# Decoder layer: cross-attention buffers laid out apart from self attention, three query projections and the mask moved ahead of its last output

## The chip, the cores and the metric

The kernel runs on one core of a Trainium2 chip. The metric is device time in microseconds. Before the change three runs gave 862.97, 862.95 and 861.61, median 862.95. Engines are named as in the profile: PE (TensorE, matmul), PEld (its weight loads), DVE (VectorE), ACT (ScalarE), POOL (GpSimd), SP (SyncE, which issues DMAs here).

## The reference

One pre-norm decoder layer over x of 8 x 128 x 512 (8 batch rows, 128 tokens, width 512), all in float32:

```
x = x + self_attention(layernorm(x))        # 32 heads of 16, 8 key heads, rotary, causal
x = x + cross_attention(layernorm(x), ctx)  # 32 heads of 128, 8 key heads, rotary by position, masked
x = x + experts(layernorm(x))               # 64 experts, softmax, top 8, weighted biases
```

In the cross attention each key head is shared by 4 query heads. Queries and keys are multiplied by rotary tables, scores are masked by `mask_BxSxS2_ik0`, and softmax and values follow.

## The kernel before

Every engine has a program written out by hand, and the order in the program is the order in which the engine works. Engines meet only at semaphores (`wait_ge`). Float32 products are made of fp32r matmuls in three terms (high by low, high by high, low by high): `product3`, lines 1191 to 1193. So each operand is split into a high part, copied by ACT, and a low part, subtracted by DVE or POOL.

**Self attention.** Rows r = 0 to 7 (batch rows), each with 8 slots u (4 heads each). In a slot PE transposes the softmax weights of u (`transpose_probs`, L1199), does some side work (`fill`), multiplies weights by values ("AV", L1313), and makes the scores two slots ahead (`scores`). DVE masks scores and finds maxima (`mask_scores`, L811), ACT takes exponentials (L535), DVE inverts the sums (L819), POOL multiplies (L394). Side work is the next row's projections, and keys and values of the cross attention, which go to DRAM. After slot 7 comes the row's output product (L1327, "output projection" below), which DVE adds to X (L895); `x1_ready` counts these adds.

**The last row (r = 7)** has no next row to prepare. Its side work is for the cross attention: DVE normalises finished rows b (`norm2`, L801), PE transposes them (`turn_xn2`, L1179), ACT and DVE split them into `xn2T_h` and `xn2T_l` (L673, L834). Row 5 is transposed in slot 7, row 6 right behind it, row 7 only after the last output. Rotary tables are transposed too (L1369).

**The lead-in.** The cross attention is 8 groups g of 8 slots b. A group's queries are 8 *pieces* m (4 heads by 2 halves of the tokens): 12 matmuls of 128x512 (`make_piece`), three DVE operations (`rotate_piece`, L1004 to L1006), one POOL sum into Q (`rotary_sum`, L468). Pieces 0 to 6 of group 0 (LEAD = 7) are made before the group loop, with the first two sets of scores (`cross_scores`, L1410). From then on a piece is made in each slot. Pieces alternate between PSUM banks 0 and 1, which the scores of self attention also use; a piece waits until DVE has rotated the piece before the last in that bank.

All of the lead-in waits for `x1_ready` of row 7: its buffers share their memory with those of self attention. So do the mask's DMA (which lands in `probsT`, used by self attention), the key loads and the value loads.

Of the kernel before, what the change touches and what calls it, by code (L numbers as in the profile page):

```python
# [7 lines left out]
F32R = mybir.dt.float32r  # L8
I32 = mybir.dt.int32
U32 = mybir.dt.uint32  # L10
ALU = mybir.AluOpType
# [3 lines left out]
P = 128  # L15
# [23 lines left out]
def decoder(nc, x, ctx, pos, mask, wq_s, wk_s, wv_s, wo_s, wq_x, wk_x, wv_x, wo_x,  # L39
# [4 lines left out]
    with ExitStack() as whole:  # L44
# [68 lines left out]
        vx = one("vx", [P, NG * XD])  # L113
        qT_h, qT_l = one("qT_h", [P, GH, P], F32R), one("qT_l", [P, GH, P], F32R)
        kT_h, kT_l = one("kT_h", [P, P], F32R), one("kT_l", [P, P])
        kTz_h, kTz_l = one("kTz_h", [P, NG, P], F32R), one("kTz_l", [P, NG, P], F32R)
        vz = one("vz", [P, 2 * VHALF])
        atT = one("atT", [P, GH, P])
# [12 lines left out]
        xn2 = two("xn2", [P, 2, E])  # L131
        table = two("table", [P, 2, NB * P])
        cosT, sinT = table[:, 0, :], table[:, 1, :]

        k_g = two("k_g", [P, 2, NB * P])
        v_in = two("v_in", [P, NB, XD])
        v_h, v_l = two("v_h", [P, 2, NB, XD], F32R), two("v_l", [P, 2, NB, XD], F32R)
        pT_h, pT_l = two("pT_h", [P, UH, P], F32R), two("pT_l", [P, UH, P], F32R)
        wo_h, wo_l = two("wo_h", [P, 2, GH, E], F32R), two("wo_l", [P, 2, GH, E], F32R)
        Q = two("Q", [P, GH, NB * P])  # L140
        ra = two("ra", [P, 2, HALF_TOK])
        rb = two("rb", [P, 2, HALF_TOK])

        maski = probsT[:].rearrange("p i h q -> p (i h q)").bitcast(I32).rearrange("p (b k) -> p b k", b=NB)
        bias = two("bias", [P, NB, P])
        oT_h, oT_l = two("oT_h", [P, GH, P], F32R), two("oT_l", [P, GH, P], F32R)
# [36 lines left out]
        mask_in, ffn_in, stored, kv_stored = sem("mask_in"), sem("ffn_in"), sem("stored"), sem("kv_stored")  # L183
        eps_set, stats_done, aggr_done, mv_done = sem("eps_set"), sem("stats_done"), sem("aggr_done"), sem("mv_done")
# [97 lines left out]
        def _(sp):  # L282
# [35 lines left out]
            def row_stores(r, last):  # L318
                if not last:
# [6 lines left out]
                    .then_inc(kv_stored, 16)  # L326
                sp.wait_ge(vx_ready, ONE + 2 * r + 2)
                sp.dma_start(v_dram[r], vx[:]).then_inc(kv_stored, 16)

            for r in range(NB - 1):  # L330
                row_stores(r, False)
            row_stores(NB - 1, True)

            sp.wait_ge(x1_ready, ONE + NB)
            sp.wait_ge(kv_stored, STORE_ONE + 32 * NB)
            sp.dma_start(maski, mask.rearrange("b q k -> q b k")).then_inc(mask_in, 16)
            sp.dma_start(k_g[:, 0, :], k_dram[0]).then_inc(kv_in, 16)
            sp.dma_start(v_in[:], v_dram[:, :, 0:XD].rearrange("b k d -> k b d")).then_inc(kv_in, 16)
# [36 lines left out]
        def _(pool):  # L375
# [80 lines left out]

            for u in range(1, NU):
                self_slot(NB - 1, u, True)
                if u in (3, 4, 5, 6):
                    split_low(0, 0, u - 3)  # L460


            pool.wait_ge(x1_ready, ONE + NB)

            def rotary_sum(m, half, head, i):

                pool.wait_ge(rope_ab, ONE + m + 1)
                nc.gpsimd.tensor_tensor(Q[:, head, half * HALF_TOK:(half + 1) * HALF_TOK], ra[:, i], rb[:, i],  # L468
                                        ALU.add).then_inc(q_ready, 1)

            for m in range(LEAD):
# [38 lines left out]
        def _(act):  # L510
# [186 lines left out]
            load_table(ACT.Exp)  # L697

            act.wait_ge(x1_ready, ONE + NB)
            act.wait_ge(kv_stored, STORE_ONE + 32 * NB)  # L700
# [4 lines left out]
            for u in range(GH + 2, 8):  # L705
                split_high(0, 0, u, True)
            for u in range(2):
                exponentials(u, CROSS0 + u, CROSS0 + u - 1)
# [67 lines left out]
        def _(dve):  # L776
# [204 lines left out]
            for u in range(1, NU):  # L981
                self_slot(NB - 1, u, True)
                if u == 1:

                    dve.wait_ge(qr_ready, ONE + NB)
                    dve.wait_ge(kx_ps, ONE + 2 * NB)
                    invert_spread(2, 0, NB - 1)
                    norm2(0)
                if u in TURN_ROW:
                    norm2(TURN_ROW[u] + 1)  # L990
                    low_xn2T(TURN_ROW[u])
            low_xn2T(6)
            add_attention(NB - 1)
            dve.wait_ge(kv_stored, STORE_ONE + 32 * NB)
            dve.wait_ge(tab_ready, NB // 2)

# [10 lines left out]

            def values_low(g, i):
# [4 lines left out]
            for m in range(LEAD):  # L1013
                rotate_piece(m, PIECES[m][0], m % 2, max(m - 1, 0))
                if m == 1:
                    invert_spread(3, NB - 1, NB)
                    norm2(NB - 1)
                    low_xn2T(NB - 1)
                if m == 3:
                    values_low(0, 0)  # L1020
                if m == 0:
                    dve.wait_ge(mask_in, 16)
                    nc.vector.tensor_scalar(bias[:], maski, 0.0, NEG, ALU.is_equal, ALU.mult).then_inc(bias_ready, 1)
                    dve.wait_ge(bias_ready, 1)
                if m in (4, 5):
                    u = m - 4
                    mask_scores(u, CROSS0 + u, CROSS0 + u - 1, bank[2 + u], bias[:, u, :], CROSS_SCALE)
                    invert_sums(u, CROSS0 + u)

# [142 lines left out]
        def _(pe):  # L1172
# [96 lines left out]

            def self_slot(r, u, last, fill=None):  # L1270
# [102 lines left out]
            def last_row_fill(u):  # L1373
                if u in TURN_ROW:
                    turn_xn2(TURN_ROW[u])
                if u in TABLE_ROWS:
                    if u == 6:
                        pe.wait_ge(kxT_ready, ONE + 2 * NB)
                    turn_tables(*TABLE_ROWS[u])
                if u == 7:  # L1380
                    pe.wait_ge(vx_ready, ONE + 2 * NB)
                    turn_xn2(6)

            for u in range(1, NU):
                self_slot(NB - 1, u, True, last_row_fill)


            pe.wait_ge(x1_ready, ONE + NB)
            pe.wait_ge(tab_ready, NB // 2)
            pe.wait_ge(xn2T_ls, NB // 2)  # L1390

            def make_piece(m, g, half, head, i, rotated, part=range(EC)):


                pe.wait_ge(ring_l, ONE + g * 8 + head + 1)
                pe.wait_ge(rope_ab, ONE + rotated)
                t = slice(half * HALF_TOK, (half + 1) * HALF_TOK)
                last = product3(bank[i][:], [(wq_h[:, head, c, :], wq_l[:, head, c, :], xn2T_h[:, c, t],
                                              xn2T_l[:, c, t]) for c in part],
                                first=(part[0] == 0), final=(part[-1] == EC - 1))  # L1400
                if part[-1] == EC - 1:
                    last.then_inc(qp_done, 1)

            def cross_scores(n, g, b, i):

                pe.wait_ge(masked, ONE + 2 * n - 2)
                pe.wait_ge(kv_in, 32 * (g + 1))
                pe.wait_ge(q_ready, ONE + g * 8 + (b // 4) * 4 + 4)
                for h in range(GH):
                    last = nc.tensor.matmul(bank[2 + b % 2][:, h * P:(h + 1) * P], Q[:, h, b * P:(b + 1) * P],  # L1410
                                            k_g[:, i, b * P:(b + 1) * P], start=True, stop=True)
                last.then_inc(s_ready, 1)

            for m in range(LEAD):
                if m == 3:
                    turn_xn2(NB - 1)
                if m == GH:

                    pe.wait_ge(xn2T_ls, NB)
                make_piece(m, 0, *PIECES[m], m % 2, max(m - 1, 0))  # L1420
                if m in (4, 5):
                    cross_scores(CROSS0 + m - 4, 0, m - 4, 0)
# [166 lines left out]
```

## Time and profile before

| | us |
|---|---|
| median of 3 runs | 862.95 (861.61 to 862.97) |
| the profiled execution: its time | 863.7 |
| the profiled execution: span, first to last instruction | 861.9 |
| last slot of self attention, output, lead-in, first slot | about 331 to 372 |

The profiled execution is 0.75 us above the median. Between its span and its time lie 1.8 us. The span begins at 0 in all rows. A timeline row reads: start, duration, engine, line, operation, output<-inputs, count, and in brackets how long the engine idled before it and who ended that. A row with a count over 1 is merged: its duration runs from the first start to the last end.

### The profile page before, as it was taken

How to read it: one execution, taken by the hardware profiler on the slowest of the kernel's cores; microseconds unless marked ns; L12 is line 12 of the kernel's file. 1: busy time of each engine (PE TensorE's matmuls, PEld its weight loads, DVE VectorE, ACT ScalarE, POOL GpSimd, SP SyncE). 2: the span in 40 equal slices, each digit the busy share in tenths (PEclk: the TensorE clock that was granted, in tenths of full speed). 3: DMA queues.
4: the chain of work that ended last, by engine and by line, in shares of the span. 5: the costliest groups of instructions: out<-in, count | busy, mean ns of one | idle time of the engine just before them, and what ended most of it. 6: DMA issues, size and time to landing. Idle time of an engine off the chain costs nothing.

```text
span 861.9 us, 14722 instructions
## 1 busy us (share of the span) xinstructions
PE 805.3 (93%) x4440; PEld 630.9 (73%) x4440; DVE 574.7 (67%) x2002; ACT 432.1 (50%) x1451; POOL 394.1 (46%) x438
## 2 busy tenths in 40 slices
PE   3599999999999988899999999999999999999997
PEld 2376666757666566678888888888888888888773
DVE  5756564655655564777677777677776676677787
ACT  2665656556565676344444444444444444444642
POOL 6644433434444343555555445455554454554200
PEclk9699999999999999999999999999999999999998
DMA  9621011010110103331211211211210212100002
GB/s 308 178 59 62 28 36 62 2 62 1 62 50 13 50 1 101 95 99 38 69 55 37 76 36 37 87 37 38 86 38 28 84 38 86 38 12 14 2 1 98
DMA packets 49373, 49.63 MB, mean 58 GB/s; under 512 B 2672, under 2 KB 37632, under 8 KB 49296
## 3 DMA queue, kind: packets, MB, share of 16 engines
q1 hardware_dynamic: 48784, 47.56, 18.0%
q0 software_dynamic: 512, 1.14, 0.4%
q8 instruction: 37, 0.61, 0.3%
q14 instruction: 40, 0.33, 0.1%
HBM read 38.20 MB, written 10.49 MB: 56 GB/s over the span
## 4 chain that ended last, share of the span: by engine, by line
PE 82%; DVE 8%; issue 3%; ACT 3%; POOL 2%; DMA 1%; SPq 1%; ACTq 0%; DVEq 0%
PE bank L1191 13%; PE bank L1193 11%; PE bank L1192 11%; PE bank L1470 7%; PE bank L1474 7%; PE bank L1471 7%; PE bank L1410 6%; PE bank L1199 6%; PE bank L1327 3%; PE bank L1313 2%; PE bank L1179 2%; DVE kTz_l L886 2%; PE bank L1503 2%; PE bank L1501 2%; PE bank L1500 2%
## 5 line engine op out<-in xcount | busy, mean ns | idle before, releaser
L394 POOL TENSOR_TENSOR probs<-exps,rsums 128x256 f32<-128x256 f32 x256 | 162.2, 645 | 188.2 <-DVE rsums L819 183.3
L535 ACT ACTIVATE exps<-neg_scores,neg_max 128x128 f32<-128x128 f32 x512 | 199.2, 394 | 14.5 <-DVE neg_max L811 14.4
L1191 PE MATMUL bank<-xn2T_l,wq_h 128*128 128x512 f32 x256 | 105.4, 412 | 1.5 <-DVE X L895 0.8
L732 ACT CAST pT_h<-bank 128x512 fp32r<-128x512 f32 x64 | 37.4, 584 | 136.8 <-PE bank L1199 136.8
L1470 PE MATMUL bank<-wo_l,oT_h 128*128 128x512 f32 x256 | 100.4, 392 | 0.3 <-issue 0.3
L1193 PE MATMUL bank<-xn2T_h,wq_l 128*128 128x512 f32 x256 | 100.2, 391 | 0.0
L1192 PE MATMUL bank<-xn2T_h,wq_h 128*128 128x512 f32 x256 | 99.8, 390 | 0.0
L1471 PE MATMUL bank<-wo_h,oT_h 128*128 128x512 f32 x256 | 99.7, 389 | 0.0
L535 ACT ACTIVATION_READ_ACCUMULATOR exps<-neg_scores,neg_max 128x1 f32 x512 | 97.5, 190 | 0.0
L819 DVE RECIPROCAL rsums<-sums 128x2 f32<-128x2 f32 x256 | 35.6, 160 | 92.4 <-ACT exps L535 89.8
L736 ACT CAST oT_h<-bank 128x512 fp32r<-128x512 f32 x64 | 37.7, 589 | 114.8 <-PE bank L1503 114.8
L468 POOL TENSOR_TENSOR Q<-ra,rb 128x512 f32<-128x512 f32 x64 | 83.9, 1310 | 17.7 <-DVE rb L1006 17.7
L1199 PEld LDWEIGHTS bank<-ident,probs 128*128 128x128 f32 x512 | 62.1, 142 | 39.2 <-issue 27.6
L1199 PE MATMUL bank<-ident,probs 128*128 128x128 f32 x512 | 77.9, 275 | 13.3 <-POOL probs L394 12.6
L455 POOL TENSOR_TENSOR wq_l<-ring,wq_h 128x512 fp32r<-128x512 f32 x32 | 41.2, 1287 | 94.3 <-ACT wq_h L664 94.3
L544 ACT COPY probsT<-bank 128x512 f32<-128x512 f32 x64 | 37.6, 587 | 92.7 <-PE bank L1199 92.7
L455 POOL TENSOR_TENSOR wo_l<-ring,wo_h 128x512 fp32r<-128x512 f32 x32 | 41.2, 1287 | 86.0 <-ACT wo_h L664 86.0
L811 DVE CUSTOM_DVE_ANT_0 neg_scores<-bank,causal 128x128 f32<-128x128 f32 x256 | 58.8, 286 | 22.6 <-PE bank L1193 22.6
L1004 DVE TENSOR_TENSOR ra<-bank,table 128x512 f32<-128x512 f32 x64 | 44.3, 691 | 44.1 <-PE bank L1193 44.0
L834 DVE TENSOR_TENSOR oT_l<-bank,oT_h 128x512 fp32r<-128x512 f32 x64 | 44.3, 692 | 41.8 <-ACT oT_h L736 41.5
L1410 PE MATMUL bank<-k_g,Q 128*128 128x128 f32 x512 | 67.8, 275 | 1.5 <-POOL Q L468 1.5
L1474 PE MATMUL bank<-wo_h,oT_l 128*128 128x512 f32 x256 | 68.6, 390 | 0.0
(174 smaller groups left out, 1764.0 us busy)
## 6 DMA issues: line engine op xcount, KB each, us to landing
ring<-in_L_xattn_Wq SPq DMA_DIRECT2D x32, 256.0 KB, 2.8
ring<-in_L_xattn_Wo SPq DMA_DIRECT2D x32, 256.0 KB, 2.7
k_cross<-kxT SPq DMA_DIRECT2D x8, 512.0 KB, 3.2
v_cross<-vx SPq DMA_DIRECT2D x8, 512.0 KB, 2.6
k_g<-k_cross SPq DMA_DIRECT2D x8, 512.0 KB, 4.1
v_in<-v_cross SPq DMA_DIRECT2D x8, 512.0 KB, 5.6
X<-in_x SPq DMA_DIRECT2D x8, 256.0 KB, 9.6
cx<-in_ctx SPq DMA_DIRECT2D x8, 256.0 KB, 2.7
```

Of the source, the lines that this page charges most:

```text
L394: nc.gpsimd.tensor_tensor(probs[:, i, h], exps[:, i, h], rsums[:, i, h].unsqueeze(2).to_broadcast([P, UH // 2, P]), ALU.mult)\
L455: nc.gpsimd.tensor_tensor(to, piece, as_read(high), ALU.subtract).then_inc(ring_l, 1)
L468: nc.gpsimd.tensor_tensor(Q[:, head, half * HALF_TOK:(half + 1) * HALF_TOK], ra[:, i], rb[:, i], ALU.add).then_inc(q_ready, 1)
L535: last = nc.scalar.activation(exps[:, i, h, :], neg_scores[:, i, h, :], ACT.Exp, bias=neg_max[:, i, h:h + 1], scale=-1.0, accum_out=sums[: ...
L1191: nc.tensor.matmul(ps, a_h, b_l, start=(first and t == 0), stop=False)
L1192: nc.tensor.matmul(ps, a_h, b_h, start=False, stop=False)
L1193: last = nc.tensor.matmul(ps, a_l, b_h, start=False, stop=(final and t == len(terms) - 1))
L1199: last = nc.tensor.transpose(ps[:, h * P:(h + 1) * P], probs[:, i, h, :], ident[:])
L1410: last = nc.tensor.matmul(bank[2 + b % 2][:, h * P:(h + 1) * P], Q[:, h, b * P:(b + 1) * P], k_g[:, i, b * P:(b + 1) * P], start=True, sto ...
L1470: nc.tensor.matmul(bank[7][:], oT_h[:, h, :], wo_l[:, i, h, :], start=(h == 0), stop=False)
L1471: nc.tensor.matmul(bank[7][:], oT_h[:, h, :], wo_h[:, i, h, :], start=False, stop=False)
L1474: last = nc.tensor.matmul(bank[7][:], oT_l[:, h, :], wo_h[:, i, h, :], start=False, stop=(h == GH - 1))
```

## The change

It changes no arithmetic and no number of matmuls. It does five things:

- **Memory.** `xn2T`, `wq`, `table`, `Q`, `ra`, `rb` and `bias` of the cross attention are placed so that they overlie nothing that the end of self attention uses; `vz` and `atT` move.
- **Mask.** Its DMA goes into the place of `bias`, ahead of the row stores on SP; DVE turns it into `bias` in place in slot 1 of the last row.
- **Three pieces earlier on PE.** Piece 0 in slot 6, piece 1 in slot 7 ahead of AV, piece 2 between AV of slot 7 and the output projection.
- **Rotations.** DVE rotates pieces 0, 1 and 2 before it adds the last output; POOL sums them before `x1_ready`. The split of the values (`values_low`, `v_l`) moves from behind piece 3 to behind piece 5.
- **Loads.** Keys and values are loaded as soon as their last store has landed.

```
@@ SP
+            sp.dma_start(maski, mask.rearrange("b q k -> q b k")).then_inc(mask_in, 16)
...
-            sp.wait_ge(x1_ready, ONE + NB)
-            sp.wait_ge(kv_stored, STORE_ONE + 32 * NB)
-            sp.dma_start(maski, mask.rearrange("b q k -> q b k")).then_inc(mask_in, 16)
+            sp.wait_ge(kv_stored, STORE_ONE + 32 * (NB - 1))
+            sp.wait_ge(last_k_stored, 16)
             sp.dma_start(k_g[:, 0, :], k_dram[0]).then_inc(kv_in, 16)
@@ ACT, behind its last row
+            take_xn2T(NB - 1)
             act.wait_ge(x1_ready, ONE + NB)
...
-            take_xn2T(NB - 1)
@@ DVE, in slot 1 of the last row
                     norm2(0)
+                    dve.wait_ge(mask_in, 16)
+                    nc.vector.tensor_scalar(bias[:], maski, 0.0, NEG, ALU.is_equal, ALU.mult).then_inc(bias_ready, 1)
+                    dve.wait_ge(bias_ready, 1)
@@ DVE, behind its last row
-            low_xn2T(6)
-            add_attention(NB - 1)
+            rotate_piece(0, PIECES[0][0], 0, 0)
+            low_xn2T(6)
+            rotate_piece(1, PIECES[1][0], 1, 0)
+            rotate_piece(2, PIECES[2][0], 0, 1)
+            add_attention(NB - 1)
+            invert_spread(3, NB - 1, NB)
+            norm2(NB - 1)
+            low_xn2T(NB - 1)
@@ PE, side work of the last row and its end
+                if u == 6:
+                    pe.wait_ge(xn2T_ls, NB // 2)
+                    pe.wait_ge(masked, ONE + 2 * (NB * NU - 2) + 2)
+                    make_piece(0, 0, *PIECES[0], 0, 0)
                 if u == 7:
                     pe.wait_ge(vx_ready, ONE + 2 * NB)
                     turn_xn2(6)
+                    pe.wait_ge(masked, ONE + 2 * (NB * NU - 1) + 2)
+                    make_piece(1, 0, *PIECES[1], 1, 0)
...
                 if u == 7:
+                    if last:
+                        make_piece(2, 0, *PIECES[2], 0, 1)
                     pe.wait_ge(wo1_in, 16 * NG)
...
-            pe.wait_ge(x1_ready, ONE + NB)
...
+            make_piece(3, 0, *PIECES[3], 1, 2, range(0, 2))
+            turn_xn2(NB - 1)
+            make_piece(3, 0, *PIECES[3], 1, 2, range(2, EC))
+            for m in range(GH, LEAD):
```

The order of PE at the end of the last row, before; `rope_x` is the rotary table, `xn` the normalised rows, `probsT,vz` is AV, `wo,atT` the output projection, and the first rows of piece 0 close it.

```order
L1369 MATMUL bank<-ident,rope_x 128x128 x4
L1313 MATMUL bank<-probsT,vz 32x128 x4
L1199 MATMUL bank<-ident,probs 128x128 x4
L1179 MATMUL bank<-ident,xn 128x128 x8
L1313 MATMUL bank<-probsT,vz 32x128 x4
L1327 MATMUL bank<-wo,atT 128x512 x4
L1191 MATMUL bank<-xn2T_l,wq_h 128x512
```

The same place of PE after the change; of each piece only the first matmul is shown.

```order
L1388 MATMUL bank<-ident,rope_x 128x128 x4
L1196 MATMUL bank<-xn2T_l,wq_h 128x512
...
L1330 MATMUL bank<-probsT,vz 32x128 x4
L1204 MATMUL bank<-ident,probs 128x128 x4
L1184 MATMUL bank<-ident,xn 128x128 x8
L1196 MATMUL bank<-xn2T_l,wq_h 128x512
...
L1330 MATMUL bank<-probsT,vz 32x128 x4
L1196 MATMUL bank<-xn2T_l,wq_h 128x512
...
L1346 MATMUL bank<-wo,atT 128x512 x4
```

Three pieces now stand ahead of the output projection, the third between AV of slot 7 and it.

The order of DVE from the split of row 5 (`xn2T_l`) on, before: `xn` is the normalising of row 6, `X` the add of the last output, `ra` and `rb` a rotation.

```order
L801 TENSOR_SCALAR xn<-X,mean_var,rstd 128x512
L834 TENSOR_TENSOR xn2T_l<-bank,xn2T_h 128x4x128 x2
L895 TENSOR_TENSOR X<-bank,X 128x512
L786 BN_STATS stats<-X 128x6
L788 BN_AGGR one_row<-stats 128x2
L790 COPY mean_var<-one_row 128x2
L1004 TENSOR_TENSOR ra<-bank,table 128x512
```

The same place of DVE after the change, from the normalising of row 6 to the add.

```order
L805 TENSOR_SCALAR xn<-X,mean_var,rstd 128x512
L838 TENSOR_TENSOR xn2T_l<-bank,xn2T_h 128x4x128
L992 TENSOR_TENSOR ra<-bank,table 128x512
L993 TENSOR_TENSOR rb<-bank,table 64x512
L994 TENSOR_TENSOR rb<-bank,table 64x512
L838 TENSOR_TENSOR xn2T_l<-bank,xn2T_h 128x4x128
L992 TENSOR_TENSOR ra<-bank,table 128x512
...
L899 TENSOR_TENSOR X<-bank,X 128x512
```

The first rotation stands behind the split of row 5, and all three stand ahead of the add.

The order of ACT in slot 7 of the last row after the change; the rows before the change are the same up to the line numbers.

```order
L546 COPY probsT<-bank 128x512
L602 COPY atT<-bank 128x512
L675 CAST xn2T_h<-bank 128x4x128 x2
L529 ACT_TABLE_LOAD
L529 ACTIVATE unused<-eps 128x1
```

The copies of rows 5 and 6 (`xn2T_h`) stand behind `atT`, the copy of AV's result, as they did.

## Rows read from the trace of the kernel before

**Rows 1.** Busy time by stretch: from:to, length, PE to POOL, PE clock, DMA.
```profile
333.00:372.00 39.00, 32.43 (x157) 24.06 (x156) 26.73 (x64) 14.93 (x40) 19.10 (x16) 1.00 0.31 99
...
400.00:500.00 100.00, 100.00 (x521) 84.86 (x520) 70.06 (x216) 45.24 (x154) 49.91 (x53) 1.00 0.19 56
```

**Rows 2.** Timeline of PE: AV of slot 7, output projection, lead-in, first slot.
```profile
334.28 0.43 PE L1313 MATMUL bank<-probsT,vz 128*32 128x128 f32 x8
335.46 3.67 PE L1327 MATMUL bank<-wo,atT 128*128 128x512 f32 x8 [0.75 <-issue]
339.91 0.50 PE L1191 MATMUL bank<-xn2T_l,wq_h 128*128 128x512 f32 x1 [0.79 <-DVE X L895]
...
349.89 0.63 PE L1179 MATMUL bank<-ident,xn 128*128 128x128 f32 x4 [1.49 <-DVE xn L801]
...
354.01 0.47 PE L1191 MATMUL bank<-xn2T_l,wq_h 128*128 128x512 f32 x1 [0.73 <-DVE rb L1006]
...
358.52 1.13 PE L1410 MATMUL bank<-k_g,Q 128*128 128x128 f32 x8 [1.50 <-POOL Q L468]
359.40 0.47 PE L1191 MATMUL bank<-xn2T_l,wq_h 128*128 128x512 f32 x1
...
362.25 1.05 PE L1410 MATMUL bank<-k_g,Q 128*128 128x128 f32 x8
...
369.82 0.50 PE L1503 MATMUL bank<-pT_l,v_h 128*128 128x512 f32 x1 [1.28 <-DVE pT_l L834]
```

**Rows 3.** Timeline of ACT behind AV of slot 7.
```profile
334.77 0.59 ACT L600 COPY atT<-bank 128x512 f32<-128x512 f32 x1 [0.88 <-PE bank L1313]
335.25 1.08 ACT L673 CAST xn2T_h<-bank 128x512 fp32r<-128x512 f32 x2
...
341.04 0.29 ACT L518 ACTIVATE spread<-mean_var,eps 128x1 f32<-128x1 f32 x1 [3.19 <-DVE mean_var L790]
341.35 1.28 ACT L527 ACT_TABLE_LOAD   x1
```

**Rows 4.** Timeline of DVE, end of self attention and lead-in.
```profile
333.04 0.54 DVE L801 TENSOR_SCALAR xn<-X,mean_var,rstd 128x512 f32<-128x512 f32 x1
335.88 1.29 DVE L834 TENSOR_TENSOR xn2T_l<-bank,xn2T_h 128x512 fp32r<-128x512 f32 x2 [2.31 <-ACT xn2T_h L673]
339.17 0.69 DVE L895 TENSOR_TENSOR X<-bank,X 128x512 f32<-128x512 f32 x1 [2.00 <-PE bank L1327]
...
343.17 0.69 DVE L1004 TENSOR_TENSOR ra<-bank,table 128x512 f32<-128x512 f32 x1 [2.16 <-PE bank L1193]
...
344.58 0.68 DVE L1006 TENSOR_TENSOR rb<-bank,table 64x512 f32<-64x512 f32 x1
345.29 0.69 DVE L1023 TENSOR_SCALAR bias<-probsT 128x1024 f32<-128x1024 int32 x1
...
356.02 1.23 DVE L834 TENSOR_TENSOR v_l<-v_in,v_h 128x1024 fp32r<-128x1024 f32 x1
```

**Rows 5.** Timeline of DVE, slot 1 into slot 2 of the last row.
```profile
310.22 1.48 DVE L801 TENSOR_SCALAR xn<-X,mean_var,rstd 128x512 f32<-128x512 f32 x1
311.62 0.28 DVE L811 CUSTOM_DVE_ANT_0 neg_scores<-bank,causal 128x128 f32<-128x128 f32 x1
```

**Rows 6.** Timeline of PE, slot 3 of the last row.
```profile
315.12 0.63 PE L1199 MATMUL bank<-ident,probs 128*128 128x128 f32 x4 [1.01 <-POOL probs L394]
```

**Rows 7.** Timeline of PE: what follows on long and short idle stretches.
```profile
13.99 0.77 PE L1191 MATMUL bank<-wq_l,xnT_h 128*128 128x512 f32 x1 [4.70 <-DVE xnT_l L834]
...
17.11 0.48 PE L1192 MATMUL bank<-wq_h,xnT_h 128*128 128x512 f32 x1
...
812.42 0.50 PE L1500 MATMUL bank<-pT_h,v_h 128*128 128x512 f32 x1 [1.72 <-ACT pT_h L732]
833.00 0.75 PE L1503 MATMUL bank<-pT_l,v_h 128*128 128x512 f32 x1 [1.15 <-DVE pT_l L834]
```

**Rows 8.** Busy time and clock behind the second of two idle stretches.
```profile
834.00:835.00 1.00, 1.00 (x6) 1.00 (x5) 0.90 (x4) 0.73 (x2) 0.00 (x0) 0.50 0.00 0
```

More of the change, by code:

```diff
@@ L113, in decoder @@
         vx = one("vx", [P, NG * XD])
+        vz = one("vz", [P, 2 * VHALF])
+        atT = one("atT", [P, GH, P])
         qT_h, qT_l = one("qT_h", [P, GH, P], F32R), one("qT_l", [P, GH, P], F32R)
@@ L316, in _, with row_stores @@
                 cross_weights(0, u)
-            def row_stores(r, last):
-                if not last:
+            def row_stores(r, k_stored, v_stored):
+                if r + 1 < NB:
                     sp.wait_ge(cxT_ps, ONE + r + 1)
@@ L455, in split_low, with rotary_sum @@
                 nc.gpsimd.tensor_tensor(to, piece, as_read(high), ALU.subtract).then_inc(ring_l, 1)
+            def rotary_sum(m, half, head, i):
+                pool.wait_ge(rope_ab, ONE + m + 1)
+                nc.gpsimd.tensor_tensor(Q[:, half, head, :], ra[:, i], rb[:, i], ALU.add).then_inc(q_ready, 1)
             for u in range(1, NU):
@@ L460, in _ @@
                     split_low(0, 0, u - 3)
+            for m in range(3):
+                rotary_sum(m, *PIECES[m], m % 2)
             pool.wait_ge(x1_ready, ONE + NB)
[L465 to L471, printed above, removed]
+            for m in range(3, LEAD):
                 rotary_sum(m, *PIECES[m], m % 2)
@@ L697, in _ @@
             load_table(ACT.Exp)
+            take_xn2T(NB - 1)
             act.wait_ge(x1_ready, ONE + NB)
-            act.wait_ge(kv_stored, STORE_ONE + 32 * NB)
+            act.wait_ge(kv_stored, STORE_ONE + 32 * (NB - 1))
+            act.wait_ge(last_k_stored, 16)
+            act.wait_ge(last_v_stored, 16)
             for u in range(GH, GH + 2):
                 split_high(0, 0, u, True)
-            take_xn2T(NB - 1)
             values_high(0, 0)
[L705 to L708, printed above, removed]
+            exponentials(0, CROSS0, CROSS0 - 1)
+            split_high(0, 0, GH + 2, True)
+            exponentials(1, CROSS0 + 1, CROSS0)
+            split_high(0, 0, GH + 3, True)
             def copy_rows(k):
@@ L1011, in values_low @@
                 low(v_l[:, i], v_in[:], v_h[:, i]).then_inc(v_ls, 1)
[L1013 to L1024, printed above, removed]
+            for m in range(3, LEAD):
+                rotate_piece(m, PIECES[m][0], m % 2, m - 1)
                 if m in (4, 5):
@@ L1028, in _ @@
                     invert_sums(u, CROSS0 + u)
+                if m == 5:
+                    values_low(0, 0)
             steps = [0]
@@ L1268, in wait_for_row, with make_piece @@
                     pe.wait_ge(ready, ONE + r + 1)
+            def make_piece(m, g, half, head, i, rotated, part=range(EC)):
+                pe.wait_ge(ring_l, ONE + g * 8 + head + 1)
+                pe.wait_ge(rope_ab, ONE + rotated)
+                t = slice(half * HALF_TOK, (half + 1) * HALF_TOK)
+                last = product3(bank[i][:], [(wq_h[:, head, c, :], wq_l[:, head, c, :], xn2T_h[:, c, t],
+                                              xn2T_l[:, c, t]) for c in part],
+                                first=(part[0] == 0), final=(part[-1] == EC - 1))
+                if part[-1] == EC - 1:
+                    last.then_inc(qp_done, 1)
             def self_slot(r, u, last, fill=None):
@@ L1382, in last_row_fill @@
                     turn_xn2(6)
+                    pe.wait_ge(masked, ONE + 2 * (NB * NU - 1) + 2)
+                    make_piece(1, 0, *PIECES[1], 1, 0)
             for u in range(1, NU):
                 self_slot(NB - 1, u, True, last_row_fill)
-            pe.wait_ge(x1_ready, ONE + NB)
[L1389 to L1402, printed above, removed]
             def cross_scores(n, g, b, i):
@@ L1409, in cross_scores @@
                 for h in range(GH):
-                    last = nc.tensor.matmul(bank[2 + b % 2][:, h * P:(h + 1) * P], Q[:, h, b * P:(b + 1) * P],
+                    last = nc.tensor.matmul(bank[2 + b % 2][:, h * P:(h + 1) * P],
+                                            Q[:, b // 4, h, (b % 4) * P:(b % 4 + 1) * P],
                                             k_g[:, i, b * P:(b + 1) * P], start=True, stop=True)
                 last.then_inc(s_ready, 1)
-            for m in range(LEAD):
-                if m == 3:
-                    turn_xn2(NB - 1)
+            make_piece(3, 0, *PIECES[3], 1, 2, range(0, 2))
+            turn_xn2(NB - 1)
+            make_piece(3, 0, *PIECES[3], 1, 2, range(2, EC))
+            for m in range(GH, LEAD):
                 if m == GH:
                     pe.wait_ge(xn2T_ls, NB)
-                make_piece(m, 0, *PIECES[m], m % 2, max(m - 1, 0))
+                make_piece(m, 0, *PIECES[m], m % 2, m - 1)
                 if m in (4, 5):
```

48 lines of the change are left out of this document (25 added, 23 removed).

## The prediction, made before the changed kernel was run

> **What bounds the kernel now.** I read the windows first. In the cross attention PE has no idle time at all, 100.00 us busy of 100 [rows 1], so what PE loses or gains before it is not made up there. In the 39 us that the change touches, PE is busy for 32.43; 6.57 are idle. PE's timeline names the pieces [rows 2]: 0.75 before the output projection, 0.79 until DVE has added the last output, 1.49 for row 7's normalising, 0.73 for a rotation, 1.50 for the POOL sum ahead of the first scores, 1.28 for pT_l in the first slot. That is 6.54, and the most that any rearrangement here could win. It also shows that PE does not pass a waiting instruction: during the 1.49 us piece 3 stands behind the transpose with all it needs.
>
> **The change part by part.** I follow PE from AV of slot 7 to the third matmul with values of the first cross slot (at 369.82), since from there on PE is full. Terms A to D are added to the time before.
>
> *Mask build (A).* The build (0.69, 345.29 to the next start about 0.7 [rows 4]) leaves the lead-in and goes into slot 1 of the last row, on DVE between the normalising of row 0 and the masking at 311.62 [rows 5]. That masking begins the moment DVE is free, and what hangs on it (exponentials, sums, POOL) makes PE wait 1.01 in slot 3 [rows 6]. No cover: the later slots start from PE's delayed work. So +0.7. In place it was not seen: the other tensor_scalar in these rows took 0.54 for 512 elements, and 1.48 beside a busy POOL [rows 4, 5], so the build lies between 0 (if something hid it) and 1.5; I take the row of the same operation. In the lead-in the 0.7 that leaves DVE counts in B. The mask's DMA, 0.5 MB issued some 270 us before its use, costs nothing; what stands behind it on SP is needed much later.
>
> *Pieces 0 and 1.* A piece takes 2.85 (359.40 to 362.25). Both stand ahead of AV of slot 7 and have their operands. AV moves from 334.28 by 2 x 2.85, less about 0.5 that PE waited in these slots (estimate: the weights of slot 7 and row 6 are ready by then). AV ends at 334.28 + 0.43 + 5.2 = 339.9.
>
> *Piece 2 and the wait it brings.* Piece 2 needs bank 0, so rotation 0 has to be done. Rotation 0 stands on DVE behind the low split of row 5; that waits for ACT's copy of row 5; and ACT makes it behind atT, which waits for AV of slot 7. The order on ACT is unchanged. So a rotation that piece 0 allowed from 334.8 on starts only after AV. The chain: AV's end (334.71) to the start of the split (335.88) is 1.17 [rows 2 to 4]; one split about 0.6 (two took 1.29); the rotation 343.17 to 345.26, 2.09; hand-over to PE 0.15. Together 4.0: piece 2 starts at 343.9 and PE stands idle for 4.0 us with the output projection queued behind it.
>
> *From there to the first scores (B).* Piece 2 ends at 346.8; the projection gives DVE its bank after 3.71 (335.46 to 339.17), at 350.5. The add, the statistics and ACT's root take 341.33 - 339.17 = 2.2, reciprocal, normalising and hand-over 0.2 + 0.54 + 0.15: row 7 is turned at 353.6, and the first half of piece 3 (1.4) fills only part of the 3.1, so PE waits about 1.7, as before (1.49). ACT loads the Exp table (1.28 and a dummy of 0.2) after the root and copies row 7 at about 354.3; copy and split (0.6 and 0.7) end at 355.6. The second half of piece 3 has ended by 355.5. Piece 4 starts at 355.7. Rotation 3 runs from 355.7 to 357.8, its POOL sum (1.3) to 359.1, first scores at 359.2 where they stood at 358.52 [rows 2]. So B = +0.7: the waits of 0.75, 0.79 and 0.73 are gone and that of 1.50 is halved, and one of 4.0 has come.
>
> *Values' low split (C).* Moved behind piece 5's masking, v_l (1.23 [rows 4]) now stands between the sums of the second scores and rotation 6. PE already waits 1.28 for pT_l, which DVE makes right behind rotation 6 [rows 2], so nothing covers it: +1.2. Bounds: 0, if DVE ran ahead, and about 1.8, if POOL's second half (0.6) gets in first.
>
> *Clock (D).* After 4.70 us idle, PE's matmuls stood 3.12/7 = 0.45 apart, against 2.85/12 = 0.24, until 17.11 [rows 7]: seven at the lower level (1.2 GHz) cost 3.12 - 7 x 0.24 = 1.4. After 1.72 us idle at 812.42 nothing happened, but after 0.55 and 1.15 close together (at 833.00) the clock stood at 0.50 [rows 7, 8]. 4.0 is near 4.70 and far above 1.72, so I count the drop: piece 2 and the projection pay +1.4, on the path. Bounds 0 and 2.8.
>
> The Trainium skill, "TensorE: Matmul & The Clock Gate", Part 1, says that the gate passes half the pulses again after the array has been idle for a while, and opens only after sustained work. It speaks against this change, which turns several short waits into one long one; no run here shows yet what 4.0 us does. By the page and by the row at 13.99 D is 1.4; by the row at 812.42 alone it would be 0 and the sum lower by that.
>
> *Loads.* k_g, v_in and wo come 7 us or more earlier. ACT waited 5 us for wo, but PE did not wait for it, so no gain. The new waits for the last stores hold only SP, behind which stand loads that nobody needs before 356.
>
> Sum: 0.7 + 0.7 + 1.2 + 1.4 = +4.0. The profiled execution took 863.7 (its span of 861.9 and 1.8 around it, which nothing here touches), so 867.7; it lies 0.75 above the median of the three runs, and against that I predict 862.95 + 4.0, rounded to 866.9.
>
> **Rivals.**
> - *No clock drop.* The 4.0 us is under the 4.70 seen. Then 0.7 + 0.7 + 1.2 = +2.6, 865.5. For it: 1.72 did nothing. Against it: two waits summing to 1.70 did.
> - *Two clock drops.* In the first cross slot PE will wait about 0.3 for v_l, run two matmuls, and wait 2.0 for pT_l: the pattern of 833.00 with more idle time. Another 1.4: +5.4, 868.3.
> - *Cover I don't see.* If C is hidden and the clock holds: 0.7 + 0.7 = +1.4, 864.35, no change by measurement.
> - *The other side: the pieces pay off.* If rotation 0 ran before AV of slot 7 ended (the copy of row 5 not held by atT), piece 2 would start at 339.9, everything behind it 4.0 earlier, and the clock would stay: 0.7 + 0.7 + 1.2 - 4.0 = -1.4, 861.5. It decides as soon as piece 2 waits under 4.0 - 2.6 = 1.4. The order on ACT and DVE speaks against it; that ACT sits idle 0.88 ahead of atT [rows 3] shows only that there would be room.
> - *The change doesn't do what it says:* a buffer still shared would keep pieces behind the last output. The waits in the new order name none such.
>
> **How the numbers follow.** Forecast 0.45, two drops 0.25, no drop 0.15, cover 0.08, a longer spell at the lower clock than any counted (870 and more) 0.03, faster side 0.04. Up to 0.2%, 1.7 us, can't be told from no change here. Slower: 0.45 + 0.25 + 0.15 + 0.03 = 0.88; same 0.08; faster 0.04. The range takes in no drop with A or C smaller (864.5) and two drops with 0.7 to spare (869.0).
>
> **What would show it.** In the profile after: PE's wait ahead of piece 2 of about 4.0, released by DVE rb, and the matmuls behind it 0.45 apart; the mask build ahead of a masking that is 0.7 late, and 0.7 on all of slots 3 to 7; the wait for pT_l at about 2 with v_l right ahead of rotation 6. Wrong it is if piece 2 starts within 1.4 us of AV's end, if the wait ahead of slot 3 stays at 1.0, or if PE idles less than 6.5 us over the stretch.

## The result, and the profile after

The changed kernel takes 870.23 us, median of four runs (868.16 to 870.52), against 862.6 for the kernel before, median of four: ratio 1.0088, 95% interval 1.0075 to 1.0102. It is slower by 7.6 us, forecast were 4.0, and 870.23 lies above the range. Here and below, medians and ratios go by fast runs alone; two of e10's ten runs, of 2782.6 and 1603.1 us, count as slow and are left out, and no trace of them is kept.

The profiled execution (868.16; span 866.2) splits as follows. The marks are the output product of row 6, the third matmul with values of the first cross slot, and PE's first wait in the last group; the kernel before has the last two in [rows 2] and [rows 7].

| us | before | after | difference |
|---|---|---|---|
| start to row 6's output product | 297.29 | 295.66 | -1.63 |
| to the third matmul with values | 72.53 | 76.64 | **+4.11** |
| to the first wait in the last group | 442.60 | 446.06 | **+3.46** |
| to the end of the span | 49.48 | 47.84 | -1.64 |

The rows that the marks rest on and that are not shown elsewhere, one of the kernel before and two after the change:

```profile
297.29 3.24 PE L1327 MATMUL bank<-wo,atT 128*128 128x512 f32 x7
```

```profile
295.66 3.67 PE L1346 MATMUL bank<-wo,atT 128*128 128x512 f32 x8
...
818.36 0.51 PE L1510 MATMUL bank<-pT_h,v_h 128*128 128x512 f32 x1 [1.68 <-ACT pT_h L736]
```

First and last line of the table go with the clock of these two executions: from 20 to 45 us it was 0.66 before and 0.73 here, and the drop that [rows 8] show did not come here. In the other runs the first line lies between 294.95 and 297.45, whichever of the two kernels they start from. The two in the middle make 7.57; the medians differ by 7.6. The first is near the forecast of 4.0; the second has no term in the forecast.

PE after the change, the lead-in, as in [rows 2] (start, duration, what it does, in brackets the idle time before it):

```profile
314.23 0.63 PE L1204 MATMUL bank<-ident,probs 128*128 128x128 f32 x4 [1.75 <-POOL probs L397]
...
338.53 0.42 PE L1330 MATMUL bank<-probsT,vz 128*32 128x128 f32 x8
342.97 0.47 PE L1196 MATMUL bank<-xn2T_l,wq_h 128*128 128x512 f32 x1 [4.01 <-DVE rb L994]
...
347.38 3.60 PE L1346 MATMUL bank<-wo,atT 128*128 128x512 f32 x8
...
354.18 0.63 PE L1184 MATMUL bank<-ident,xn 128*128 128x128 f32 x4 [1.82 <-DVE xn L805]
...
359.90 1.13 PE L1418 MATMUL bank<-k_g,Q 128*128 128x128 f32 x8 [0.66 <-POOL Q L463]
...
369.62 0.47 PE L1510 MATMUL bank<-pT_h,v_h 128*128 128x512 f32 x1 [0.18 <-issue]
...
372.30 0.50 PE L1513 MATMUL bank<-pT_l,v_h 128*128 128x512 f32 x1 [1.98 <-DVE pT_l L838]
```

The first row is the wait in slot 3 that was 1.01 [rows 6]. The wait ahead of piece 2 is 4.01, forecast 4.0; the four behind it stand where 0.75, 0.79, 1.49, 0.73, 1.50 and 1.28 stood. Why PE waits ahead of piece 2 stands on ACT and DVE, which answer to [rows 3] and [rows 4]: ACT is idle for 3.44 and copies row 5 only behind `atT`; DVE is idle for 7.44 until it has that copy.

```profile
339.02 0.58 ACT L602 COPY atT<-bank 128x512 f32<-128x512 f32 x1 [3.44 <-PE bank L1330]
339.50 1.08 ACT L675 CAST xn2T_h<-bank 128x512 fp32r<-128x512 f32 x2
```

```profile
340.13 0.69 DVE L838 TENSOR_TENSOR xn2T_l<-bank,xn2T_h 128x512 fp32r<-128x512 f32 x1 [7.44 <-ACT xn2T_h L675]
...
342.14 0.68 DVE L994 TENSOR_TENSOR rb<-bank,table 64x512 f32<-64x512 f32 x1
...
368.31 1.20 DVE L838 TENSOR_TENSOR v_l<-v_in,v_h 128x1024 fp32r<-128x1024 f32 x1
```

Windows of the changed kernel (from:to, length, busy time of PE, PEld, DVE, ACT, POOL with counts, clock, DMA). In the first, behind the wait of 4.0, the clock is 0.50, its lower level; the second lies in the cross attention.

```profile
345.00:346.00 1.00, 1.00 (x4) 0.81 (x3) 0.54 (x1) 0.00 (x0) 0.38 (x1) 0.50 0.00 0
450.00:750.00 300.00, 300.00 (x1553) 252.74 (x1552) 212.31 (x643) 132.22 (x440) 153.51 (x160) 1.00 0.18 54
```

The same stretch of the kernel before:

```profile
450.00:750.00 300.00, 300.00 (x1568) 254.85 (x1566) 213.61 (x646) 133.98 (x446) 153.73 (x162) 1.00 0.18 54
```

PE is busy for 300.00 of 300 in both at the same clock, and still gets fewer matmuls through, 1553 for 1568. The third matmul with values marks the slots: the first of group 1 and that of group 6 lie 40 slots apart. Before:

```profile
429.87 0.39 PE L1503 MATMUL bank<-pT_l,v_h 128*128 128x512 f32 x1
...
729.34 0.39 PE L1503 MATMUL bank<-pT_l,v_h 128*128 128x512 f32 x1
```

After:

```profile
432.84 0.39 PE L1513 MATMUL bank<-pT_l,v_h 128*128 128x512 f32 x1
...
734.71 0.39 PE L1513 MATMUL bank<-pT_l,v_h 128*128 128x512 f32 x1
```

(729.34 - 429.87) / 40 = 7.487 us for a slot before, (734.71 - 432.84) / 40 = 7.547 after: 0.060 in each of some 58 slots, 3.5 us. Grouped by line over 450 to 750 (count, busy us, mean ns of one, idle before), the products with `wo` are what became longer. Before:

```profile
L1470 PE MATMUL bank<-wo_l,oT_h 128*128 128x512 f32 x160 | 62.2, 389 | 0.0
L1471 PE MATMUL bank<-wo_h,oT_h 128*128 128x512 f32 x160 | 62.2, 389 | 0.0
L1474 PE MATMUL bank<-wo_h,oT_l 128*128 128x512 f32 x161 | 43.2, 390 | 0.0
```

After:

```profile
L1480 PE MATMUL bank<-wo_l,oT_h 128*128 128x512 f32 x160 | 63.4, 396 | 0.0
L1481 PE MATMUL bank<-wo_h,oT_h 128*128 128x512 f32 x160 | 63.3, 396 | 0.0
L1484 PE MATMUL bank<-wo_h,oT_l 128*128 128x512 f32 x160 | 43.7, 395 | 0.0
```

From start to start they went from 227 to 233 or 234 ns (means over 40 slots); the products with values went the other way, from 228 to 232 down to 227. Nothing in the order of PE changed there. What changed is where the buffers lie. The list under Memory in the description of the change names neither `wo` nor `oT`, but both moved: by the kernels' allocations, counted in bytes from the start of a partition, `wo` from 144416 to 167744 and `oT` from 205856 to 156704. Keys, values and softmax weights moved too; `xn2T` and `wq` stayed.

### The profile page after: what moved, and what is told of

It reads as the page before. It is cut to its first block, busy times and chain, and to the rows that moved or that the text cites. A ratio compares the mean times of both kernels' runs of the same rounds, so it can differ in the third digit from the quotient of the medians.

```text
span 866.2 us, 14725 instructions
## 1 busy us (share of the span) xinstructions
PE 808.5 (93%) x4440; PEld 630.8 (73%) x4440; DVE 573.7 (66%) x2002; ACT 431.6 (50%) x1451; POOL 394.4 (46%) x438
## 4 chain that ended last, share of the span: by engine, by line
PE 82%; DVE 8%; issue 3%; ACT 3%; POOL 2%; DMA 1%; SPq 1%; ACTq 0%; DVEq 0%; POOLq 0%
PE bank L1196 13%; PE bank L1198 12%; PE bank L1197 12%; PE bank L1480 7%; PE bank L1481 7%; PE bank L1484 7%; PE bank L1418 6%; PE bank L1204 6%; PE bank L1346 3%; PE bank L1330 2%; DVE kTz_l L890 2%; PE bank L1184 2%; PE bank L1513 2%; PE bank L1510 2%; PE bank L1511 2%
```

## Experiments

Each run is one profiled execution, e10 and e17 were timed besides. Since the clock at the start and the end differs from one execution to the next, by 1 to 3 us in total, what e1 to e16 show rests on two lengths inside the trace, not on the total: the *lead-in* (row 6's output product to the third matmul with values; 72.53 before, 76.64 after) and the *slot* (7.487 before, 7.547 after). Kernels that place `wo` and `oT` alike have slots equal to 0.001 in different runs. The lead-in is less certain: e2 and e12, which have the changed kernel's order, took 76.66 and 76.34.

### The lead-in

**e3: ACT copies rows 5 and 6 in slot 7, ahead of `atT`.**

```
@@ ACT, slot 7 of the last row, ahead of the copy into atT
+                    if last:
+                        take_xn2T(5)
+                        take_xn2T(6)
...
```

The two copies are taken out where they stood.

> The changed kernel with ACT's copies of rows 5 and 6 ahead of atT in the last slot of self attention, so that the split of row 5 and rotation 0 no longer stand behind AV. Theory of the prediction: PE's wait of 4.0 us ahead of piece 2 goes to under 0.3, the lower clock behind it goes too, and from the last row's AV to the third matmul with values it is 5.4 us shorter (4.0 of wait and 1.4 of clock). Rival: the projections ahead only change places with other waits, row 7 or the POOL sums come last, and less than 3 us is gained. The slot of the cross attention stays at 7.55.

Measured: 863.46. PE's timeline:

```profile
337.81 0.43 PE L1332 MATMUL bank<-probsT,vz 128*32 128x128 f32 x8
338.23 0.47 PE L1198 MATMUL bank<-xn2T_l,wq_h 128*128 128x512 f32 x1
...
365.98 0.56 PE L1515 MATMUL bank<-pT_l,v_h 128*128 128x512 f32 x1 [1.97 <-DVE pT_l L840]
```

Piece 2 follows AV without a wait, at full clock; the lead-in is 365.98 - 294.95 = 71.03, 5.6 less than after. That is the wait of 4.01 and the clock drop behind it: piece 2 took 4.41 after the change (342.97 to 347.38) and 2.82 here (338.23 to 341.05), 1.59 less. It shows that the copies behind `atT` made the wait, as the forecast said. But here the clock fell in the first cross slot, behind the waits of 0.19 and 1.97:

```profile
367.00:368.00 1.00, 1.00 (x3) 0.75 (x3) 0.69 (x1) 1.00 (x6) 0.79 (x1) 0.50 0.19 55
```

The first group took 7.802 a slot (mean of its first 7) against 7.570 after, 1.6 us. The same waits did nothing in the profiled execution after the change, in e2 and in e8; the drop followed them in e3, e5 and e12.

**e4: the values' low split behind piece 3 again.**

```
             for m in range(3, LEAD):
                 rotate_piece(m, PIECES[m][0], m % 2, m - 1)
+                if m == 3:
+                    values_low(0, 0)
...
-                if m == 5:
-                    values_low(0, 0)
```

> The changed kernel with the low split of the values (v_l) back behind rotation 3, as before the change. Theory of the prediction: the wait for pT_l in the first cross slot falls from 1.98 to about 0.8, and the first slot starts its third matmul with values 1.2 us earlier against the first scores. Rival: rotation 3's POOL sum, on which the first scores wait, is held by v_l (2.30 for 1.29 before the change), so that the first scores come up to 1.0 later and little is won.

Measured: lead-in 371.87 - 295.39 = 76.48, a gain of 0.16, which is within what runs of one order differ by. The wait for `pT_l` fell from 1.98 to 1.21, but that ahead of the first scores grew from 0.66 to 1.63. The reason is the POOL sum that they wait for, in e4:

```profile
358.18 2.23 POOL L463 TENSOR_TENSOR Q<-ra,rb 128x512 f32<-128x512 f32 x1 [7.45 <-DVE rb L994]
```

and after the change:

```profile
358.47 1.28 POOL L463 TENSOR_TENSOR Q<-ra,rb 128x512 f32<-128x512 f32 x1 [7.46 <-DVE rb L994]
```

In e4 DVE's split of the values (358.07, 1.23 long) began just ahead of the sum, which took 0.95 longer. The Trainium skill, "SBUF — State Buffer", "SBUF: two separate sides", says that DVE with two inputs from SBUF and POOL hold a pair of ports by turns, for a whole instruction; the trace agrees, by these 0.95 us. So term C is a true cost, but in the new lead-in the old place costs nearly the same.

**e8: the mask built behind the normalising of row 6.** The lines of the build are taken out of slot 1.

```
                     norm2(TURN_ROW[u] + 1)
+                    if u == 7:
+                        dve.wait_ge(mask_in, 16)
+                        nc.vector.tensor_scalar(bias[:], maski, 0.0, NEG, ALU.is_equal, ALU.mult).then_inc(bias_ready, 1)
+                        dve.wait_ge(bias_ready, 1)
                     low_xn2T(TURN_ROW[u])
```

> The changed kernel with the mask build taken out of slot 1 and put behind the normalising of row 6, where DVE was idle for 7.44 us. Theory of term A: PE's wait ahead of slot 3 goes from 1.75 to about 1.0 and all that follows comes 0.7 earlier: 76.6 to 75.9 from the output product of row 6 to the third matmul with values; the wait of 4.0 ahead of piece 2 stays, since the build ends long before. Rival: the later slots of the row wait for POOL or ACT anyway and take the 0.7 back; then the wait ahead of slot 3 falls and another of slots 4 to 7 grows by as much. Cross slot 7.547 as after in either case.

Measured: the wait ahead of slot 3 is 1.02 (after 1.75, before 1.01 [rows 6]):

```profile
314.15 0.63 PE L1205 MATMUL bank<-ident,probs 128*128 128x128 f32 x4 [1.02 <-POOL probs L397]
```

and the lead-in 372.30 - 296.31 = 75.99, 0.65 less. The wait of 4.0 stays (4.08). Term A (0.7) is shown.

### The cross slot

The bytes count from the start of a partition. All buffers of a few KB lie one behind the other, so a gap moves everything behind it. `wo` is what a product streams through PE, `oT` its weights. Both are written by other engines as well: `wo` by ACT and POOL, `oT` by ACT and DVE.

**e1: 32 bytes ahead of `wo` in the kernel before** (`wo`, `Q`, `ra`, `rb`, `bias`, `oT` move).

```
+        two("gap", [P, 8])
         wo_h, wo_l = two("wo_h", [P, 2, GH, E], F32R), two("wo_l", [P, 2, GH, E], F32R)
```

> The kernel before with 32 empty bytes per partition put ahead of wo_h, so that wo_h, wo_l and all behind them (Q, ra, rb, bias, oT) start at a multiple of 64 bytes as wo does after the change, where before they started 32 past one. Nothing else moves. Theory 'start of wo': the matmuls with wo take 395 to 396 ns in place of 389, a slot of the cross attention 7.55 us in place of 7.48, some 3.5 us over the kernel. Rival 'order of the buffers' (which buffer lies near which, above all oT and wo) or 'phase of the engines after the lead-in': the slot stays at 7.48.

**e2: 32 bytes more in the gap of the changed kernel** (`xn2`, `wo`, `ra`, `rb`, `bias` move).

```
-        two("gap", [P, 712])
+        two("gap", [P, 720])
```

> The changed kernel with the gap ahead of xn2 and wo 32 bytes longer (720 elements for 712), so that wo starts 32 bytes past a multiple of 64 again, as before the change. Theory 'start of wo': the matmuls with wo fall from 396 to 389 ns and the slot from 7.55 to 7.48 us, some 3.5 us in the cross attention; the lead-in keeps its wait of 4.0 us. Rivals 'order of the buffers' and 'phase of the engines': the slot stays at 7.55.

Measured: e1 7.513, e2 7.547. In e1 neither the 7.55 of the theory nor the 7.48 of its rivals came. So 32 bytes alone change the slot, but the start of `wo` by itself is not what decides: e2 gave nothing back.

**e5: the changed kernel with most buffers at the bytes of before.** Of the edit only the new lines of the layout are shown; the halves of `Q` change places, and the key load waits for one more store.

```
         Q = two("Q", [P, 2, GH, HALF_TOK])
+        xn2 = Q[:, 0, 0:2, :]
+        v_h, v_l = two("v_h", [P, 2, NB, XD], F32R), two("v_l", [P, 2, NB, XD], F32R)
         pT_h, pT_l = two("pT_h", [P, UH, P], F32R), two("pT_l", [P, UH, P], F32R)
         wo_h, wo_l = two("wo_h", [P, 2, GH, E], F32R), two("wo_l", [P, 2, GH, E], F32R)
+        k_g = two("k_g", [P, 2, NB * P])
+        two("gap", [P, 1024])
+        v_in = two("v_in", [P, NB, XD])
         ra = two("ra", [P, 2, HALF_TOK])
         rb = two("rb", [P, 2, HALF_TOK])
+        oT_h, oT_l = two("oT_h", [P, GH, P], F32R), two("oT_l", [P, GH, P], F32R)
         bias = two("bias", [P, NB, P])
...
```

> The changed kernel with v_h, v_l, pT_h, pT_l, wo_h, wo_l, ra and rb back at the byte offsets that they have before the change (Q, k_g, v_in, xn2, oT and bias fill what is left); the key load also waits for the last value store. Theory 'places': the 0.060 us that a steady cross slot gained comes from where the buffers lie, so the slot goes back from 7.547 to 7.487 and the stretch from the third matmul with values to that of the last group from 446.1 to 442.6; the lead-in keeps its 76.6 from the output product of row 6 to the third matmul with values. Time about 3.5 below the changed kernel's. Rival 'rhythm': the order of the lead-in leaves the engines in another phase, and that sets the slot; then it stays at 7.547 and the time near the changed kernel's. Against both, if only the remainder of the address by 64 bytes counted, e1 would already have given the whole 0.060.

Measured: slot 7.487, products with `wo` as before:

```profile
L1479 PE MATMUL bank<-wo_l,oT_h 128*128 128x512 f32 x160 | 62.2, 389 | 0.0
```

The lead-in stays at 76.35. The places make the 3.5 us of the slots, the new order does not. `oT` lies 4096 bytes lower than before, not at its old place. The stretch of the cross attention was 444.14 (373.67 to 817.81), 1.5 over the expected 442.6, since the clock dropped in its first slot. The total was 868.64, no less than the changed kernel's: there were three clock drops, at 344, 375 and 818, and a late start, 297.32 at row 6's output product.

**e7, e11, e13, e14, e15: the kernel before with a gap ahead of `Q` (e7: 32 bytes; `wo` stays) or ahead of `oT` alone (32, 64, 128, 256 bytes).** The edit of e11:

```
         bias = two("bias", [P, NB, P])
+        two("gap", [P, 8])
         oT_h, oT_l = two("oT_h", [P, GH, P], F32R), two("oT_l", [P, GH, P], F32R)
```

> The kernel before with 32 bytes put between wo and Q, so that Q, ra, rb, bias and oT move by 32 and wo, v and pT stay. Theory 'wo's own place' (what PE streams): slot 7.487 as before, matmuls with wo 227 ns apart. Theory 'the others' (where the buffers that DVE, POOL and ACT write lie against what PE reads, or oT, the weights of the products with wo): slot about 7.51 as in e1, with wo at 229 to 230 ns and v at 236 or so.

> The kernel before with 32 bytes put ahead of oT alone (the weights of the products with wo); nothing else moves. Theory 'weights against stream': the two operands of a matmul are in step when wo and oT lie the same remainder past 64 bytes (before 227 ns apart, changed kernel and e7 with different remainders 231 to 234); then the products with wo go to about 233 here, and the slot to about 7.56, though nothing that DVE or POOL write in a rotation has moved. Rival 'other engines': Q, ra, rb or bias made e7 slow; then the slot stays at 7.487 and wo at 227.

> The kernel before with 64 bytes put ahead of oT alone. Theory 'weights against stream, by 64 bytes': the remainder is as before, so slot 7.487 and wo at 227 ns. Rival: any other place of oT gives another rhythm; then wo lies between 229 and 234 and the slot between 7.51 and 7.57.

> The kernel before with 128 bytes put ahead of oT alone: distance from wo_h to oT_h 61568, a multiple of 128, not of 256. Theory '128': slot 7.487 and the products with wo 227 ns apart, as before. Theory '256', or that any move of oT against its old place disturbs: slot 7.55 to 7.57, wo at 231 to 236.

> The kernel before with 256 bytes put ahead of oT alone: remainders past 256 bytes as before, (32, 32). Theory '256': slot 7.487, products with wo 227 ns apart, matmul for matmul as before. Rival 'a larger period or no rule': slot 7.55 to 7.57 as in every other move of oT alone.

**e12: the changed kernel with `oT` alone 32 bytes further**, **e16: the kernel before with 64 bytes ahead of `wo`** (all behind it move). The first:

```
+        two("gap0", [P, 8])
         oT_h, oT_l = two("oT_h", [P, GH, P], F32R), two("oT_l", [P, GH, P], F32R)
-        two("gap", [P, 712])
+        two("gap", [P, 704])
```

and the second is e1 with `[P, 16]`.

> The changed kernel with oT alone moved by 32 bytes (the gap behind it is 32 bytes smaller), so that wo and oT have the same remainder by 64 bytes. Theory 'weights against stream': products with wo fall from 234 to 227 to 230 ns, the slot from 7.547 to between 7.47 and 7.51, about 2 to 4 us less over the cross attention; the lead-in as in the changed kernel, 76.6. Rival: the slot stays at 7.547, since it hangs on wo's own place or on other engines' buffers.

> The kernel before with 64 bytes put ahead of wo, so that wo, Q, ra, rb, bias and oT move together and the distance from wo_h to oT_h stays 61440. Theory 'distance': no slot of 7.55 or more, the products with wo below 231 ns. Whether it is 7.487 (as at a remainder of 32 by 64 bytes, before and e5) or 7.513 (as at 0, e1 and e12) tells whether the common remainder by 64 makes that difference: 7.487 by that. Rival 'any change of place': 7.55 or more.

All of them, sorted by the remainders that the starts of `wo` and `oT` leave past 256 bytes (slot as above; ns from start to start of the products, by the three lines):

| `wo`, `oT` past 256 | kernels | slot, us | products with `wo`, ns |
|---|---|---|---|
| 32, 32 | before, e5, e15, e10 | 7.487 | 227, 227, 228 |
| 64, 64 | e1, e12 | 7.513 | 230, 230, 228 |
| 96, 96 | e16 | 7.533 | 230, 231, 232 |
| 64, 32 | after, e3, e4, e8 | 7.547 | 234, 233, 233 |
| 96, 32 | e2 | 7.547 | 232, 230, 230 |
| 32, 96 | e13 | 7.563 | 236, 231, 234 |
| 32, 64 | e7, e11 | 7.567 | 234, 231, 233 |
| 32, 160 | e14 | 7.570 | 233, 234, 232 |

In the kernel before, moving `oT` alone is enough: e11, in which nothing else moves, equals e7 matmul for matmul within 1 ns. That disposes of `Q`, `ra`, `rb` and `bias`, which moved in e7 and not in e11. Whether PE's reading of `oT` counts or the writing by ACT and DVE is not separated. The theories on the way fell: "by 64 bytes" with e13, "by 128" with e14. e7 (7.567) met neither 7.487 nor 7.51, and e16 (7.533) stays under 7.55, as its theory of equal distance asks, but is neither of the two values named for it. 256 fits: `oT` 128 bytes further costs what any other shift does, 256 further costs nothing (one run each). Line groups of e14:

```profile
L1471 PE MATMUL bank<-wo_l,oT_h 128*128 128x512 f32 x158 | 62.5, 396 | 0.0
```

and of e15:

```profile
L1471 PE MATMUL bank<-wo_l,oT_h 128*128 128x512 f32 x160 | 62.3, 389 | 0.0
```

Equal remainders give 7.487 to 7.533, unequal ones 7.547 to 7.570, so equality is not the whole rule. And e12 shows it on the changed kernel: 32 bytes ahead of `oT`, and 0.034 of the 0.060 are back, over 58 slots some 2 us. Within a slot the slower matmuls stand in runs, the same ones in each of 40 slots (a position differs from slot to slot by at most 1 ns before and 3 ns after the change), and a run can reach into the products beside it: in e11 products with values change (pT_h,v_h from 228 to 236 ns) though neither of their operands has moved. Why PE is held is not shown by any record.

### All together

**e10**: e3, e8, the places of e5, and the first values split in idle time (high part on ACT behind the table of the root, low part on DVE ahead of the last add).

```
@@ ACT, behind its last row
             load_table(ACT.Sqrt)
+            values_high(0, 0)
             spread_of(NB - 1, NB, 2 * NB)
@@ DVE, behind its last row
             rotate_piece(2, PIECES[2][0], 0, 1)
+            values_low(0, 0)
             add_attention(NB - 1)
...
```

> The changed kernel with all of it: rows 5 and 6 copied by ACT ahead of atT (e3), the mask built in DVE's idle time (e8), the places of e5, and the first values split early: high part on ACT behind the load of the root's table, low part on DVE ahead of the last add, both in idle time. By the terms: 72.5 from row 6's output product to the third matmul with values before; after 76.6; e3 takes 5.5, the mask build 0.7, the values' low split about 1.2: 69.2. The cross attention as before, 442.6. So 3.3 under the kernel before, about 859.3, ratio 0.996, if the places hold what e5 expects; 862.8, ratio 1.000, if the slot stays at 7.547. Rival: the clock falls in the first cross slot as it did in e3 (1.6 us), then 860.9, or POOL's sum ahead of the first scores takes back what the values give, as in e4.

Measured: 859.0, median of eight runs, beside 861.5 for the kernel before; ratio by the record 0.9968, interval 0.9954 to 0.9982: a little faster than the kernel before. Lead-in 365.39 - 296.16 = 69.23, slot 7.487. PE's waits:

```profile
348.41 0.63 PE L1185 MATMUL bank<-ident,Q 128*128 128x128 f32 x4 [1.82 <-DVE Q L806]
...
354.12 1.13 PE L1419 MATMUL bank<-k_g,Q 128*128 128x128 f32 x8 [0.67 <-POOL Q L462]
...
365.39 0.50 PE L1514 MATMUL bank<-pT_l,v_h 128*128 128x512 f32 x1 [1.21 <-DVE pT_l L839]
```

Of PE's waits between AV of slot 7 and the third matmul with values three are left, 3.7 in all, and the clock did not fall in the lead-in or the first slot. (`Q` as the normalised row is `xn2`, which borrows its place.)

**e17**: e10 with 224 bytes ahead of all buffers of the cross attention, so that they start at multiples of 256.

```
+        two("front", [P, 56])
         xn2T_h, xn2T_l = two("xn2T_h", [P, EC, NB * P], F32R), two("xn2T_l", [P, EC, NB * P], F32R)
```

> The kernel of e10 with 224 bytes put ahead of all buffers of the cross attention, so that all that PE reads there (xn2T, wq, v, pT, wo, oT, Q, k_g) starts at a multiple of 256. Theory '256, the smaller the common remainder the better' (96: 7.533, 64: 7.513, 32: 7.487): slot below 7.487, between 7.46 and 7.48, that is 0.5 to 1.6 us less than e10, 857.6 to 858.7 beside a kernel before of 861.5, ratio 0.995 to 0.997. Rival 'only equality counts' : 7.487 and the time of e10, ratio 0.997. Rival 'no rule': 7.51 or more, ratio 0.999 or more.

Measured: 858.2, ratio 0.9952, interval 0.9936 to 0.9968, slot 7.483. The intervals of e10 and e17 overlap; by the trace 0.003 x 58 = 0.2 us is all that the slots give. That a smaller common remainder is better in itself is not borne out (0: 7.483, 32: 7.487). Another reading fits all these runs and is untested: in those at 7.483 and 7.487 `wo` and `oT` share their remainder with the operands of the products beside them too (`v`, `pT`, `xn2T`, `wq`), while in e1, e12 and e16, at 7.513 and 7.533, the two agree with each other, at 64 or 96, and those operands stay at 32.

## Why the prediction was wrong

- **The step that failed** is the first one: "In the cross attention PE has no idle time at all" [rows 1], and so only what PE loses or gains before it was counted. That is true and does not say that the work there takes the same time. The memory edit moved the operands of 58 slots, and the sum had no term for that, not even a bound. What the runs showed in its place is +3.46 from 0.060 us more in each slot, nearly as much as all terms together; e5 takes it back with the places alone, and e7 and e11 bring a like loss, 0.080 a slot, into the kernel before by a shift of 32 bytes. Operations and waits were bounded there, the places of the operands were not.
- **The terms that were there** came out at +4.11 against 4.0, each near its forecast. A: 0.74 more wait in slot 3 (1.01 to 1.75), forecast 0.7; e8 gave it back. B: the first scores came 64.24 behind row 6's output product (359.90 - 295.66) and 61.23 before (358.52 - 297.29), 3.01 more; less A and the clock that is 0.7, as forecast. C: from there to the third matmul with values 12.40 for 11.30, 1.1 against 1.2. The wait ahead of piece 2 was 4.01 for 4.0; that it fits to the hundredth is luck, since its terms were rounded (the split took 0.69 for about 0.6).
- **D, the clock**: the drop came (0.50 from 344 to 347) and made piece 2 take 4.41 in place of 2.85, 1.56 against a forecast of 1.4; the projection, which was to pay a part, came behind it and did not (3.60). The Trainium skill, "TensorE: Matmul & The Clock Gate", Part 1, has a drop after idle time as a rule; the trace agrees with it at 4.0 us of idle time. The rival with no drop fell in all six profiled executions that have the wait of 4.0.
- **The rival with two drops** is half right: in three of the six profiled executions with these waits the second one came in the first cross slot. It does not make the 3.46: the execution in which that was measured has no second drop, and e5 has both drops and the slot of before. Whether the three other executions behind the median of 870.23 had it is not known, since no trace of them is kept.
- **The rival that pays off** (rotation 0 ahead of AV's end) is what e3 is. It named its condition rightly, the copy of row 5 not held by `atT`, and its price: -1.4 in the sum, 71.03 - 72.53 = -1.50 in the lead-in of e3. What the order on ACT said against it was right.

## What to carry to other kernels

A change of memory layout is a change of the steady state too: look at the mean duration and the spacing of the matmuls that stay the same, before anything else, also where PE is 100% busy. In this kernel the slot was as fast as before only where streamed operand and weights of the products with `wo` started at the same remainder past 256 bytes, and not in all such layouts; padding of a few bytes sets it. Whether another kernel wants the same is read from its own spacing after moving one operand by 32 bytes. When work is moved ahead of a wait, follow every engine that feeds it: here two copies behind the wrong one on ACT turned a gain of 1.5 us in the lead-in into a loss of 4.1.

## What the runs showed of the hardware

- The spacing of back-to-back 128x512 products with `wo` went from 227 to between 231 and 236 ns with nothing changed but where one operand lies (e11, e13, e14), at full clock and with PE shown busy throughout. "PE, ACT, and DVE's dedicated pair never wait on anyone", says the Trainium skill, "SBUF — State Buffer", "SBUF: two separate sides"; that speaks of engines that hold each other up, and no run here shows whether PE waits on another engine; the measured spacing is not free of the place.
- The clock can fall behind waits of 0.19 and 1.97 us that stand 2.7 us apart, and it need not: it fell in three of six executions (e3, e5, e12), and not in the changed kernel's, e2 and e8.
